# New turn orders for the two streams of an eight-core transformer decoder

## The chip, the cores and the metric
One Trainium2 chip, all 8 cores. Every core runs the same program on its own share of the batch, with nothing exchanged between them. The metric is device time in microseconds (us) of the slowest core, as the median of several runs.

## What is computed
A pre-norm decoder of 4 layers, each with a self-attention, a cross-attention and a feed-forward, each added to `x` of shape (16, 256, 128) behind a layer norm without parameters:

```python
x = x + L0_attn(layernorm(x))        # 16 heads in windows of 64 tokens
x = x + L0_xattn(layernorm(x), ctx)  # 16 heads, 64 context keys
x = x + L0_ffn(layernorm(x))         # 16 experts that choose 32 tokens each, and a shared one
x = x + L1_attn(layernorm(x))        # one head of 32, low-rank values
x = x + L1_xattn(layernorm(x), ctx, mask)
x = x + L1_ffn(layernorm(x))         # quantised to 8 bits
x = x + L2_attn(layernorm(x))        # 16 heads, 256 keys
x = x + L2_xattn(layernorm(x), ctx)  # 16 heads of 64, and a gated feed-forward
x = x + L2_ffn(layernorm(x))         # 8 experts, best 2 of each token
x = x + L3_attn(layernorm(x))        # 16 heads, 256 keys
x = x + L3_xattn(layernorm(x), ctx)
x = x + L3_ffn(layernorm(x))         # linear, and a routed low-rank part
```

## The kernel before
Each core holds two of the 16 sequences, stream 0 and stream 1 (S0 and S1 below), with buffers, four banks of PSUM and semaphores of their own. A stream goes through the sublayers L0a, L0x, L0f, L1a, L1x, L1f, L2a, L2x, L2f, L3a, L3x, L3f one after the other (a = self-attention, x = cross-attention, f = feed-forward), with a norm between two. Within a stream nearly every step waits for a step on another engine, so one stream alone leaves each engine idle much of the time; the other stream is there to fill it.

For each engine and stream a Python generator issues the instructions. It stops at each `yield`, which stands ahead of a wait. The order in which an engine takes the two streams is written out by hand in a string of digits, `ORDER`: a digit lets that stream's generator run to its next `yield` (2 is the set-up work that fills constants on VectorE and GpSimd):

```python
            for n in ORDER[kind]:
                next(programs[int(n)], END)
```

So a string says only in which order an engine's queue holds the steps of S0 and S1. The instructions, their waits and the order within a stream are the same whatever the string is. But an engine works its queue in order: a step whose wait is not yet met holds up every step behind it, those of the other stream too.

The names of steps as they are used below (sublayer, then step; the lines are those of the trace):
- Norm: `var` (VectorE, L142 and L145), `rstd` (GpSimd, L173), `xn` (VectorE, L159), `xT` (TensorE, L240), `xnT` (ScalarE, L254).
- Attention of many heads: `q`, `k` (TensorE, L337, L352), `s1` first scores (L493 or L681), `max` (VectorE, L621; L716 in L2a), `negm` (L626, L627), `qmax` (L631), `s2` second scores (TensorE, L527), `e` exponentials (ScalarE, L580; L700 in L2a), `pv` (TensorE, L543), `on` (VectorE, L644 and L645), `oT`, `y` (TensorE, L398, L404), `x` (VectorE, L649). In cross-attentions `k`, `kl`, `ks`, `vaug` prepare the context.
- L0f: `xt` (TensorE, L882), `gu` (L903), `y` (L942); its exponentials and Gelu are on ScalarE. L1a: `e` (ScalarE, L793), `x` (VectorE, L825).
- L2x: `s` (L1235), `ff` (L1255), `o` (L1264), `turn` (L1245), all TensorE. L2f: `up` (L1446), `dn` (L1433), both TensorE.
- Set-up: VectorE's `copied` (L2085, L2086) frees a chain of 13 GpSimd steps (L1980, then L1986, L1988, L1990 for each of four arrays of L1f), each waiting for the one before it.

ScalarE's Exp, Gelu and Silu each have a table of their own: in the trace an ACT_TABLE_LOAD stands where the last of these three functions that ran was another one; Copy, Identity and Relu bring none. There are 15.

Of the kernel before, what the change touches and what calls it, by code (L numbers as in the profile page):

```python
# [1584 lines left out]
def l3f_vector(nc, dve, link, K, S, L, before):  # L1585
# [38 lines left out]
    for e, r in enumerate(RANKS):  # L1624
# [26 lines left out]
END = "end"  # L1651
ORDER = dict(
    tensor=(
        "0100000100100010001001000010101111000110011000000110101001000101001101000101011101010111011101101101"
        "1101110101011010000100000111001100101111101110001100000010101000000000010001011011111010011110111001"
        "1001101110101001001010000011100100110001001001010111010110100110011101010011010101110001100100100010"
        "1111010101100011000000000111001001110010101010100001001110100011110111111011111111111111110101110001"
        "1000101000011001010000100111000010011001001100011100010100111011100101111101111001011011110100111010"
        "0000101011001101101001001000111000110111011101101110010101111000111"
    ),  # L1660
    vector=(
        "2002100010000000010011021211100111111001000202000000100000101110111011001112111011011000011001110111"
        "0001101100011100001010000110011000011000000010110111011100110011111100101001010001010100100001111011"
        "0000000000110110010101011111000110010011000111000110100111000000010101001111011111001010101101100110"
        "1011110010110011001100010111110101111011111101011001000010101000100110100000111011111011111111100000"
        "10001100110000010001101111011111111000001011010011011110101"
    ),
    scalar=(
        "0000010011110000100100000000100011111000001010111111000100000011111001110000111101111111100010110010"
        "0001011100011101011000000011010011000100000011111001101001000011110111101001001001000111010001010001"  # L1670
        "0001000111001011101011101101110011111011011100001100001111000110000000000100100011011011000000100001"
        "1101010001011111111111111111111111111110000010011111101000000000010000000000011000111111001110000011"
        "111011111111111110011011000100101011010111100001010000111100011111001101101101101"
    ),
    gpsimd=(
        "01000111000222222222221112220001110000001111110000000111111100011100011100011100011100110011"
    ))


# [566 lines left out]
```

## Time and profile before
| what | value |
|---|---|
| median of 3 runs | 417.28 us (417.13 to 417.4) |
| the profiled execution, its own time | 417.7 us |
| its span on the slowest core (core 5), first to last instruction | 415.1 us |
| spans of the 8 cores | 410.8 to 415.1 us |
| granted TensorE clock, mean of a core | 0.841 to 0.865 |
| TensorE matmuls busy, core 5 | 333.1 us of the span |
| VectorE, ScalarE, GpSimd busy, core 5 | 226.5, 188.2, 34.5 us |

The span lies 2.6 us below the time of its own execution, which is time around the instructions. No engine is busy through the whole span, so the time is set by how well the two streams' chains fit together. PE is TensorE's matmuls, DVE is VectorE, ACT is ScalarE, POOL is GpSimd. The granted clock is 1.0 at 2.4 GHz and 0.5 at 1.2 GHz.

### The profile page before, as it was taken

How to read it: one execution, taken by the hardware profiler on the slowest of the kernel's cores; microseconds unless marked ns; L12 is line 12 of the kernel's file. 1: busy time of each engine (PE TensorE's matmuls, PEld its weight loads, DVE VectorE, ACT ScalarE, POOL GpSimd, SP SyncE). 2: the span in 40 equal slices, each digit the busy share in tenths (PEclk: the TensorE clock that was granted, in tenths of full speed). 3: DMA queues.
4: the chain of work that ended last, by engine and by line, in shares of the span. 5: the costliest groups of instructions: out<-in, count | busy, mean ns of one | idle time of the engine just before them, and what ended most of it. 6: DMA issues, size and time to landing. Idle time of an engine off the chain costs nothing.

```text
span 415.1 us, 6522 instructions; the slowest of 8 cores (410.8 to 415.1 us)
## 1 busy us (share of the span) xinstructions
PE 333.1 (80%) x2570; PEld 225.5 (54%) x2570; DVE 226.5 (55%) x642; ACT 188.2 (45%) x452; POOL 34.5 (8%) x54
## 2 busy tenths in 40 slices
PE   0798876989887779848778889999998498887865
PEld 0555443446374446415427679999996243554443
DVE  6563657456545484485796572432217980166453
ACT  1222233242443434489598368546453247543410
POOL 3004810000000010000100100000000000010020
PEclk9999995589997595956976999999999756897955
DMA  7999482000000000000000000000000000000000
GB/s 184 300 339 322 136 320 87 0 3 2 0 2 2 0 2 2 0 1 2 0 0 2 1 2 0 2 0 2 2 0 2 1 2 1 2 2 0 2 0 25
DMA packets 4077, 18.14 MB, mean 44 GB/s; under 512 B 1360, under 2 KB 2384, under 8 KB 3664
## 3 DMA queue, kind: packets, MB, share of 16 engines
q1 hardware_dynamic: 4048, 17.74, 13.5%
q8 instruction: 20, 0.33, 0.3%
q14 instruction: 9, 0.07, 0.1%
HBM read 17.47 MB, written 0.26 MB: 43 GB/s over the span
## 4 chain that ended last, share of the span: by engine, by line
PE 60%; DVE 21%; ACT 10%; issue 4%; DMA 1%; SPq 1%; POOL 1%; POOLq 0%; DVEq 0%; ACTq 0%
PE ps L1433 7%; PE ps L1446 7%; DVE negm L621 5%; PE ps L543 5%; PE ps L527 4%; ACT e L700 3%; PE ps L903 2%; PE ps L1264 2%; DVE negm L716 2%; PE ps L1255 2%; PE ps L1116 2%; PE ps L506 2%; DMA mask_col_u<-in_mask_col 1%; PE ps L555 1%; PE ps L493 1%
## 5 line engine op out<-in xcount | busy, mean ns | idle before, releaser
L173 POOL TENSOR_TENSOR rstd<-mv,neg_half 128x2 f32<-128x2 f32 x24 | 17.1, 713 | 351.7 <-DVE mv L145 316.9
L621 DVE TENSOR_REDUCE negm<-ps 128x8 f32<-128x512 f32 (+2 forms) x48 | 37.4, 815 | 7.6 <-PE ps L499 2.7
L1474 ACT ACTIVATE scratch<-ps,weights_sb 128x256 f32<-128x256 f32 x64 | 26.0, 477 | 21.6 <-PE ps L1446 21.4
L1433 PE MATMUL ps<-weights_sb,scratch 128*128 128x128 f32 x256 | 33.1, 278 | 0.0
L1433 PEld LDWEIGHTS ps<-weights_sb,scratch 128*128 128x128 f32 x256 | 32.0, 191 | 1.3 <-DVE x_sb L1510 0.5
L1446 PE MATMUL ps<-xnT,weights_sb 128*128 128x256 f32 x128 | 31.3, 384 | 0.0
L580 ACT ACTIVATE e<-ps 128x512 f32<-128x512 f32 (+1 forms) x40 | 19.6, 534 | 23.4 <-PE ps L527 12.9
L700 ACT ACTIVATE e<-ps,negm 128x256 f32<-128x256 f32 x64 | 29.4, 486 | 1.6 <-DVE negm L716 1.4
L527 PE MATMUL ps<-operands 32*64 32x256 f16 (+2 forms) x192 | 24.8, 348 | 5.3 <-DVE operands L631 2.6
L1510 DVE SCALAR_TENSOR_TENSOR x_sb<-ps,gate,x_sb 128x128 f32<-128x128 f32 x32 | 9.7, 345 | 30.4 <-PE ps L1435 30.4
L1446 PEld LDWEIGHTS ps<-xnT,weights_sb 128*128 128x128 f32 x128 | 22.9, 190 | 2.5
L493 PE MATMUL ps<-operands 32*128 32x64 f16 (+2 forms) x288 | 19.8, 231 | 4.8 <-DVE operands L449 2.6
L716 DVE TENSOR_REDUCE negm<-ps 128x4 f32<-128x1024 f32 x16 | 19.3, 1220 | 6.2 <-PE ps L681 6.1
L240 PE MATMUL ps<-weights_sb,xn 128*128 128x128 f32 x48 | 11.6, 328 | 11.3 <-DVE xn L159 10.3
L254 ACT ACTIVATE xnT<-ps 128x256 f32<-128x256 f32 x22 | 8.4, 384 | 26.9 <-PE ps L240 26.8
L159 DVE TENSOR_SCALAR xn<-x_sb,mv,rstd 128x128 f32<-128x128 f32 x48 | 14.5, 343 | 8.5 <-POOL rstd L173 8.4
L493 PEld LDWEIGHTS ps<-operands 32*128 32x128 f16 (+1 forms) x288 | 12.3, 103 | 11.7 <-issue 5.3
L527 PEld LDWEIGHTS ps<-operands 32*64 32x64 f16 (+1 forms) x192 | 8.4, 121 | 18.7 <-ACT e L580 7.0
L506 PE MATMUL ps<-ident_h,nm 128*128 128x128 f16 (+1 forms) x72 | 9.1, 303 | 8.6 <-DVE nm L627 8.6
L681 PE MATMUL ps<-operands 32*128 32x256 f16 x64 | 8.0, 354 | 9.5 <-ACT e L700 7.0
L240 PEld LDWEIGHTS ps<-weights_sb,xn 128*128 128x128 f32 x48 | 5.5, 158 | 15.6 <-DMA weights_sb<-in_weights 7.4
L700 ACT ACTIVATION_READ_ACCUMULATOR e<-ps,negm 128x1 f32 x64 | 14.0, 218 | 0.0
(342 smaller groups left out, 732.6 us busy)
## 6 DMA issues: line engine op xcount, KB each, us to landing
weights_sb<-in_weights SPq DMA_DIRECT2D x1, 6536.0 KB, 25.6
weights_sb<-in_weights SPq DMA_DIRECT2D x1, 4116.0 KB, 15.2
weights_sb<-in_weights SPq DMA_DIRECT2D x1, 1890.0 KB, 30.9
weights_sb<-in_weights SPq DMA_DIRECT2D x6, 257.5 KB, 7.6
weights_sb<-in_raw SPq DMA_DIRECT2D x1, 706.0 KB, 5.3
weights_sb<-in_raw SPq DMA_DIRECT2D x1, 512.0 KB, 7.4
heads<-in_heads SPq DMA_DIRECT2D x1, 512.0 KB, 9.3
weights_sb<-in_weights SPq DMA_DIRECT2D x1, 402.0 KB, 6.1
```

The lines of the kernel that those rows point to most:

```text
L173: nc.gpsimd.tensor_tensor(S.rstd[:], S.mv[:, 0:TILES, 1], K.neg_half[:], ALU.pow).then_inc(S.G.sem, S.G.hit(L, "rstd"))
L493: ins = nc.tensor.matmul(out, S.qop[r, g * nq + t * P:][:, 0:mq], S.kop[r, g * nk:(g + 1) * nk], start=L != "L0a", stop=L not in ("L0a", " ...
L506: ins = nc.tensor.transpose(S.misc_h[:, g * nq + t * P:][:, 0:mq], S.nm[0:mq, t, g], K.ident_h[0:mq, 0:mq])
L527: ins = nc.tensor.matmul(out, S.kop[r, g * nk + k * P:][:, 0:mk], S.qop[r, g * nq:(g + 1) * nq], start=L != "L0a", stop=L != "L0a")
L543: ins = nc.tensor.matmul(out, values, S.probs((n * SLOTS + j) * kt + k)[:, i * nq:(i + 1) * nq], start=k == 0, stop=k == kt - 1)
L580: nc.scalar.activation(S.probs(u)[:, 0:cols], scores, ACT.Exp, bias=bias, scale=scale)\
L621: nc.vector.tensor_reduce(out, scores, X, ALU.max, negate=True).then_inc(V.sem, V.hit(L, "max", u))
L700: ins = nc.scalar.activation(S.e[:, bank, n * SEQ:(n + 1) * SEQ], S.bank(bank)[:, n * SEQ:(n + 1) * SEQ], ACT.Exp, bias=S.negm[:, t, g, j: ...
L716: nc.vector.tensor_reduce(out, scores, X, ALU.max, negate=True).then_inc(V.sem, V.hit(L, "max", u))
L1433: nc.tensor.matmul(out, S.scratch[:, (e % 2) * 1024 + c * SEQ + t * P:][:, 0:P], W(L, "w2")[:, (e * MOE_C + c) * P:][:, 0:P], start=c == 0 ...
L1446: ins = nc.tensor.matmul(S.bank(n % 3)[:, c * SEQ:(c + 1) * SEQ], W(L, "w1")[:, e * MOE_H + (2 * i + c) * P:][:, 0:P], S.xnT[:], start=Tru ...
L1474: ins = nc.scalar.activation(S.scratch[:, (e % 2) * 1024 + (2 * i + c) * SEQ:][:, 0:SEQ], S.bank(n % 3)[:, c * SEQ:(c + 1) * SEQ], ACT.Gel ...
```

## The change
Only the four strings are replaced. Each holds as many digits of each stream as before.

```diff
--- before.py
+++ after.py
@@ -1651,29 +1651,29 @@
 END = "end"
 ORDER = dict(
     tensor=(
-        "0100000100100010001001000010101111000110011000000110101001000101001101000101011101010111011101101101"
-        "1101110101011010000100000111001100101111101110001100000010101000000000010001011011111010011110111001"
-        "1001101110101001001010000011100100110001001001010111010110100110011101010011010101110001100100100010"
-        "1111010101100011000000000111001001110010101010100001001110100011110111111011111111111111110101110001"
-        "1000101000011001010000100111000010011001001100011100010100111011100101111101111001011011110100111010"
-        "0000101011001101101001001000111000110111011101101110010101111000111"
+        "1000000100100010001100100011010101111100110010001000011011011011100001110010011000101110110111011101"
+        "1000111000011011000100100010010110101001111110100101000010001000001100010001111100100101111010111111"
+        "0011011010010110011001000110010001100101101001011000111000010011011110001111000000110100011001010111"
+        "0010101111110100101100100000111010000001110001110000100011111011111111100110001100111011110011110001"
+        "0011000010000000101101101110000111000010011100100001010011100001111111110110110101101011110101010110"
+        "0001001011000110110011001001010110110011011011101110001110111000111"
     ),
     vector=(
-        "2002100010000000010011021211100111111001000202000000100000101110111011001112111011011000011001110111"
-        "0001101100011100001010000110011000011000000010110111011100110011111100101001010001010100100001111011"
-        "0000000000110110010101011111000110010011000111000110100111000000010101001111011111001010101101100110"
-        "1011110010110011001100010111110101111011111101011001000010101000100110100000111011111011111111100000"
-        "10001100110000010001101111011111111000001011010011011110101"
+        "2002100010000000000110102121111111111000100200021011021010100100001011111111111100000010010010101110"
+        "1010101010001101000101111000000111000000001000110110111101111111110010000000110011100111111000000011"
+        "0100001011001001001111000101010011111000101010010000110000110010010000011111111111111100011101001111"
+        "0010100111000011001111111001100111000001101010111011000001000000011100000101110101111111111111000001"
+        "10001101010000000110101111110111110000110011011001011110101"
     ),
     scalar=(
-        "0000010011110000100100000000100011111000001010111111000100000011111001110000111101111111100010110010"
-        "0001011100011101011000000011010011000100000011111001101001000011110111101001001001000111010001010001"
-        "0001000111001011101011101101110011111011011100001100001111000110000000000100100011011011000000100001"
-        "1101010001011111111111111111111111111110000010011111101000000000010000000000011000111111001110000011"
-        "111011111111111110011011000100101011010111100001010000111100011111001101101101101"
+        "0001000000111111101000000001100100001101111000011111011101110000000100110101111110101010001110010000"
+        "1000101110110011010101011000001010110000111000010100111011111111001000001100100100111100001001011100"
+        "1010101011000010000011101110110011110110110110000101010011011111000110000001100000100010001101000111"
+        "0001111111111101100110110100111111111000100000101111100010000000001000000000001111110011100111000001"
+        "111011111111111101011101000001110011111110000100000010111001110111100101111000111"
     ),
     gpsimd=(
-        "01000111000222222222221112220001110000001111110000000111111100011100011100011100011100110011"
+        "01000111000222222211122222220001110001110001110000000111111100011100011100011100011100110011"
     ))
 
 
```

What that does to the queues, read off the two sets of strings:
- VectorE: S0's L0a `on` stood ahead of S1's L0a `max.1`; now it stands behind S1's `max.1` to `max.3`, `negm` and `qmax`. S1's L0a `on`, `x`, `var` and L0x `kl` stood behind S0's L0x `max.0` to `max.3` and `negm`; now they stand ahead of S0's `max.0`, and S1's L0a `xn` and L0x `vaug` stand between S0's `max.0` and `max.1`.
- GpSimd: S1's L0a `rstd` stood behind 11 of the 13 set-up steps; now it stands behind 7.
- TensorE: S1's L0a `pv.0` stood behind S0's L0x `s1.2`; now it stands right behind S0's L0x `q`. S1 is moved up by some 2 to 15 places against S0 from there to the end of L2f. Ahead of S0's first L2f `up` stood S1's L2x up to `s.3`; now S1's L2x up to `turn.2`, which is three `ff`, two `o` and three `turn` more. From S0's L3a `q` on the queue is as before but for moves by a few places.
- ScalarE: between S0's last exponentials of L2a (`e.7`) and S1's first (`e.0`) stood seven small steps of both streams; now none. Changes of table come to 13 in place of 15: the two that go are one change from Gelu to Exp and one back, where S0's L1a met S1's L0f.

## Rows read from the trace of the kernel before
**Rows 1.** The page: the span, and the granted clock in 40 equal slices.
```profile
span 415.1 us, 6522 instructions; the slowest of 8 cores (410.8 to 415.1 us)
...
PEclk9999995589997595956976999999999756897955
```
**Rows 2.** Spans and mean granted clock of cores 0 and 5.
```profile
core 0: 410.8 us, clock 0.865
...
core 5: 415.1 us, clock 0.841
```
**Rows 3.** Stretches: length, busy PE, PEld, DVE, ACT, POOL, clock, DMA share, GB/s.
```profile
20.00:62.00 42.00, 35.34 (x326) 21.65 (x325) 23.59 (x75) 12.10 (x33) 14.34 (x16) 1.00 0.79 275
62.00:123.00 61.00, 51.27 (x420) 30.15 (x420) 34.40 (x103) 22.41 (x41) 2.09 (x3) 0.81 0.06 19
...
226.00:240.00 14.00, 10.84 (x70) 8.55 (x70) 8.65 (x27) 5.44 (x11) 1.76 (x2) 1.00 0.00 1
240.00:315.00 75.00, 75.00 (x524) 69.16 (x525) 26.31 (x87) 43.03 (x90) 1.39 (x2) 1.00 0.00 1
```
**Rows 4.** Timeline of POOL: start us, us, engine, line, operation [idle before it].
```profile
37.55 1.01 POOL L1980 TENSOR_TENSOR tmp<-tmp,half 128x4 f32<-128x4 f32 x1 [4.11 <-DVE tmp L2086]
38.64 1.94 POOL L1986 TENSOR_SCALAR weights_sb<-weights_sb 128x512 f32<-128x512 f32 x1
...
47.41 0.62 POOL L1990 TENSOR_SCALAR w2q<-weights_sb 128x512 bf16<-128x512 f32 x1
...
50.95 0.72 POOL L173 TENSOR_TENSOR rstd<-mv,neg_half 128x2 f32<-128x2 f32 x1 [1.27 <-DVE mv L145]
```
**Rows 5.** Timeline of DVE around L0a and L0x of both streams.
```profile
28.49 0.28 DVE L645 TENSOR_TENSOR on<-ps,rden 64x128 f32<-64x128 f32 x1
...
32.58 0.25 DVE L631 TENSOR_TENSOR operands<-ps,operands 128x256 f16<-128x256 f16 x1
...
37.32 0.15 DVE L2086 COPY tmp<-ps 128x4 f32<-128x4 f32 x1
...
43.28 2.48 DVE L621 TENSOR_REDUCE negm<-ps 128x8 f32<-128x512 f32 x4 [0.76 <-PE ps L493]
...
51.71 0.67 DVE L159 TENSOR_SCALAR xn<-x_sb,mv,rstd 128x128 f32<-128x128 f32 x2 [0.20 <-POOL rstd L173]
```
**Rows 6.** One stretch: S0's last L2a exponentials to S1's first (columns as in rows 3).
```profile
198.00:206.20 8.20, 5.72 (x42) 3.84 (x42) 6.09 (x17) 3.92 (x8) 0.69 (x1) 1.00 0.00 0
```
**Rows 7.** Timeline of PE: an `ff`, an `o` and a `turn` of S1's L2x.
```profile
254.85 1.03 PE L1255 MATMUL ps<-xnT,weights_sb 128*128 128x256 f32 x4
255.72 1.05 PE L1264 MATMUL ps<-weights_sb,operands 128*128 128x128 f32 x8
256.61 0.60 PE L1245 MATMUL ps<-weights_sb,e 128*128 128x128 f32 x4
```
**Rows 8.** Timeline of PE: S0's norm behind L2f, and its L3a `q`.
```profile
296.71 0.39 PE L240 MATMUL ps<-weights_sb,xn 128*128 128x128 f32 x2
...
311.81 0.65 PE L337 MATMUL ps<-xnT,weights_sb 128*128 128x256 f32 x2
```
**Rows 9.** Timelines of ACT and PE: two table loads, and the step ahead of S1's `y`.
```profile
111.92 1.28 ACT L793 ACT_TABLE_LOAD   x1
...
115.67 1.28 ACT L984 ACT_TABLE_LOAD   x1
...
119.73 0.41 PE L183 MATMUL ps<-ctxT,weights_sb 128*128 128x64 f32 x2 [0.79 <-DVE x_sb L825]
```
**Rows 10.** Timeline of PE: L0f's `xt` and `gu`, first S0's, then S1's.
```profile
77.30 3.78 PE L882 MATMUL ps<-e,xn 128*128 128x512 f32 x4
...
84.66 5.34 PE L903 MATMUL ps<-weights_sb,e 128*32 128x512 f32 x32 [0.54 <-DVE scratch L1046]
...
100.14 1.88 PE L882 MATMUL ps<-e,xn 128*128 128x512 f32 x4
...
105.85 1.92 PE L903 MATMUL ps<-weights_sb,e 128*32 128x512 f32 x16
```

## The prediction
> **What bounds the kernel now.** I read the page first. The span is 415.1 us, and the clock in its 40 slices falls to half in several places and is whole through the long stretch of L2f [rows 1]. The cores differ: the one with the clock at 0.865 takes 410.8 us, the one at 0.841 takes 415.1 us, with the same instructions [rows 2]. So 4.3 us hang on when the clock falls, and that is the first bound on what I can't work out.
>
> Next the stretches [rows 3]. From 240 to 315 us TensorE is busy all 75.00 us: there the time is the sum of its matmuls. Ahead of that it isn't: 6.66 us of 42 are free from 20 to 62 us, 9.73 of 61 up to 123, 3.16 of the 14 before 240. There the chains of the two streams set the pace, and the time goes where neither has a step ready. The new orders change no duration and no wait, so they can gain or lose only in two ways: by such free time of TensorE ahead of 240 us, and by the clock. What comes behind 315 us has the same order and should take as long as before.
>
> One more thing is to be seen at the end of the full stretch. S0 has its norm turned at 296.71 us, but its L3a starts at 311.81, since that stands behind S1's L2f in the queue [rows 8]. S0 waits some 15 us. It runs ahead of S1 by more than it can use, so a delay of S0 alone costs nothing as such; a delay of both does.
>
> **The change, part by part.**
>
> *L0a.* S0's `on` ended at 28.77 us; now it stands behind S1's `qmax`, which ended at 32.83 [rows 5]. S1's steps up to there move up too, so S0 loses between nothing and the 4.1 us between the two. S1's three `max`, `negm` and a turn on TensorE must still come first, so I take 3, near the row. S0's lead pays that, but not what hangs on S0: the set-up's `copied` stands in the queue behind S0's norm of L0a, and ended at 37.47 us [rows 5]. S1's inserted steps are partly made up before it, so I put it 1.4 us later, at 38.9, with 0 and 3 as ends.
>
> *GpSimd.* This is the step that decides my forecast. From `copied` the chain of set-up steps runs without a pause: its first starts at 37.55, and its seventh ends at 47.41 + 0.62 = 48.03 us [rows 4], 10.6 us after `copied`. S1's `rstd` now stands behind these seven. So it can't start before 38.9 + 10.6 = 49.5 us, where before it started at 50.95, having waited for its `var`, not for the chain [rows 4]. How early is `var` now? It ended at about 50.9. The work of S0 that stood ahead of it on VectorE and no longer does is four `max`, 2.48 us [rows 5], and `negm` and `qmax`, which I estimate at two more of these: 2.48 + 2 x 0.62 = 3.7 in all. That gives 47.2 us. So S1's `rstd` waits 2.3 us in GpSimd's queue for a chain that nobody needs before L1f. Behind it S1's `xn` waits at the head of VectorE's queue, and behind `xn` S0's `max.1`, which has its scores. So both streams stand. `rstd` ends at 50.2, `xn` (0.67 us) at 51.0, and S0's `max.1` starts there or later; before, its four `max` began at 43.28, the second thus at about 43.9 [rows 5]. S0 loses 7.1 us, S1 gains about 1. The cost to the whole is the time in which both stand: **+2.3 us**, between 0 (`var` is as late as the chain) and 3.8 (`var` earlier by as much again as `copied` slips).
>
> *L0f to L1f.* S1 is closer behind S0. Each takes cover from the other as before, in a nearer step. I see no sum to one side and take 0.
>
> *Table loads.* Two loads of 1.28 us go [rows 9]. The load at 111.92 only moves: one change from Gelu to Exp remains. The one at 115.67 delayed S1's L0f, but S1's `y` stood behind S0's L1x `k`, which itself waited 0.79 us for S0's `x` [rows 9]; so it was covered. I take 0; if both lay on the path the gain would be 2.56.
>
> The Trainium skill, in "ScalarE: Activation LUTs", section "What ACT_TABLE_LOAD costs", puts a switch at 2.66 us with its drain, where the row here has 1.28; by the page the two would be 5.3 us of ScalarE, and the sum, were none of it covered, lower by that.
>
> *L2a.* Between S0's last exponentials and S1's first lie 8.20 us, in which ScalarE is busy for 3.92 [rows 6]. Now the small steps come earlier and S1's block follows at once, so up to 4.28 us of ScalarE's idle time can go. But S1 can no longer start while S0 is late: S0's block, 7.1 us later than before, ends at about 205.1, and S1's start was 206.20. What is saved in the gap S0's lateness eats. I take 0, with -4.28 and +4.3 as ends (the second if S0 slips by as much again on its way).
>
> *L2x and L2f.* Three `ff`, two `o` and three `turn` of S1's L2x come ahead of S0's L2f: 3 x 1.03 + 2 x 1.05 + 3 x 0.60 = 7.0 us of TensorE [rows 7]. They leave the full stretch, which is then shorter by as much, while S0's L2f starts later by about its 7.1 us. These cancel; the ends are the 3.16 us that were free before 240 us [rows 3], filled, and the same again lost. The work of L2f itself is the same, and S0's wait of 15 us shrinks.
>
> **Sum.** +2.3 us. Against the profiled execution's own 417.7 us that is 420.0; the median of the runs stands 0.4 lower, at 417.28, so the forecast is **419.6 us**. I count 0.2% (0.8 us) as about what a measurement of this kernel can tell from no change.
>
> **The rivals.**
> 1. *The two L2a blocks pack (faster).* The place is ScalarE from S0's first L2a exponentials to S1's last; the price is the 4.28 us of idle time there [rows 6]. It decides from the point at which S0's `e.7` ends before about 202 us, that is, S0 has made up 3 of its 7.1 us between L0x and L2a, and S1's L2a scores are ready by then. Then the gap gives 4.28, less the 1.4 of `copied`: 417.3 - 2.8 = **414.5 us**. For it: S0 gets turns there that S1 took before, and TensorE is free for 9.73 us from 62 to 123 us and 3.16 ahead of 240 [rows 3]. Against it: the in-order queues above. Chance 0.38; the spread of the cores [rows 2] puts it between 412.5 and 416.4.
> 2. *The stand at 47 us brings down the clock (slower still).* The clock is whole up to 62 us and 0.81 in the next stretch, where TensorE is free for 9.73 us [rows 3]. S0's `xt` took 3.78 us there and S1's, later at the whole clock, 1.88; S0's `gu` took 5.34 us for 32 matmuls, and 16 of S1's 1.92 [rows 10]. If S1's L0f, which now comes close behind S0's, falls into the slow time too, it costs 1.90 and 5.34 - 2 x 1.92 = 1.50 more: 419.6 + 3.4 = **423.0 us**. Chance 0.12. The Trainium skill has for this, in "TensorE: Matmul & The Clock Gate", section "Part 1: The HAM clock gate", that the slow clock is the resting state and activity is what lifts it; by it a stand of both streams is the kind of place where the clock goes.
> 3. *It doesn't do what its words say, or it cancels.* The stand on GpSimd and the packing at L2a come out alike, or the cores only come closer together: **417.3 us**. Chance 0.12.
>
> **How the numbers follow.** The forecast (418.2 to 421.5 us) has 0.38, the slower rival 0.12, so slower 0.50; the first rival makes faster 0.38, the third makes no change 0.12. The range goes down to 413.0 (the gap of L2a closed whole, 417.28 - 4.28) and up to 423.0. What it leaves out is a faster case with the clock on its side as well, and the far end of rival 2: together under 2 in 10. As both signs hold much of the chance, the forecast's own range is 418.2 to 421.5.
>
> **What would show it.** Right: on GpSimd S1's first `rstd` behind L0a starts within 0.1 us of the end of the seventh set-up step, without a wait for `var`; VectorE then has a gap of 2 us or more ahead of S1's `xn`; S0's `max.1` at about 51 us; S1's first L2a exponentials within 1 us of S0's last, at 205 to 210; TensorE full for under 75 us; L3a of S0 starting some 2 us later than 311.81. Wrong: `rstd` waits for `var`; S0's last L2a exponentials end before 202 us; L3a starts before 310. The stretch from there to the end being off by more than 2 us would mean that the clock fell otherwise, which I can't place.

## The result, and the profile after

Four runs of the changed kernel take 434.94 us in the median (434.47 to 435.46), against 417.20 (416.96 to 417.40) for the kernel before: 4.2% slower, ratio 1.0424 with a 95% interval from 1.0403 to 1.0444. The prediction said 419.6, at most 423.0. The ratio rests on the executions in the fast state alone; two of the changed kernel's four count as slow, as one die was over 1% longer than the other, but their times (434.93 and 435.46 us) lie among the rest, as that of e1's slow profile does among its run's. The profiled execution took 434.47 us; its slowest core is core 6.

The page of the changed kernel, its span and the granted clock in 40 slices, and the spans and clocks of cores 5 and 6:

```profile
span 431.8 us, 6521 instructions; the slowest of 8 cores (421.9 to 431.8 us)
...
PEclk9999985579997566896579999999997556885555
```
```profile
core 5: 422.0 us, clock 0.837
core 6: 431.8 us, clock 0.799
```

Against [rows 1, 2] two things stand out. The last ten slices, which were `9756897955`, are `7556885555`. And the cores differ more: they were within 4.3 us, now one takes 431.8 us and seven take 421.9 to 424.8. In the five executions on record nearly all cores fall into three groups, near 422, near 424.5 and near 432 us, other cores each time, with one to four cores in the last group, from which the slowest always comes. In the profiled execution seven cores lose some 10 us, and one loses 17.

One reading of [rows 1, 3] has to be put right here. The `9`s at the start of PEclk and the clock of 1.00 from 20 to 62 us are not the full clock: they are time for which the trace has no clock record. On all eight cores of both kernels the first record is a rise to 1.0, at 54.0 to 61.6 us before and 55.4 to 89.0 after. Ahead of it TensorE runs at the half clock: on core 5 before, a 256-wide f16 matmul takes 0.42 us in the median there, 0.42 in later stretches at 0.5 and 0.27 at 1.0. The step of [rows 9] that takes 0.41 us at 119.73 takes 0.69 early on (timeline of PE):

```profile
31.89 0.69 PE L183 MATMUL ps<-ctxT,weights_sb 128*128 128x64 f32 x2
```

So the printed mean clocks are too high, and those of two cores can't be compared closely.

What was forecast of the steps is there. GpSimd, VectorE and ScalarE on core 5 (timelines; columns as in [rows 4, 5]):

```profile
38.33 1.01 POOL L1980 TENSOR_TENSOR tmp<-tmp,half 128x4 f32<-128x4 f32 x1 [3.05 <-DVE tmp L2086]
...
48.19 0.62 POOL L1990 TENSOR_SCALAR w2q<-weights_sb 128x512 bf16<-128x512 f32 x1
48.89 0.72 POOL L173 TENSOR_TENSOR rstd<-mv,neg_half 128x2 f32<-128x2 f32 x1
```
```profile
30.77 0.28 DVE L645 TENSOR_TENSOR on<-ps,rden 64x128 f32<-64x128 f32 x1
...
38.10 0.15 DVE L2086 COPY tmp<-ps 128x4 f32<-128x4 f32 x1
...
45.65 0.27 DVE L145 BATCH_NORM_AGGREGATE mv<-stats 128x2 f32<-128x9 f32 x2
...
49.64 0.60 DVE L159 TENSOR_SCALAR xn<-x_sb,mv,rstd 128x128 f32<-128x128 f32 x2 [2.44 <-POOL rstd L173]
...
50.64 1.89 DVE L621 TENSOR_REDUCE negm<-ps 128x8 f32<-128x512 f32 x3
```
```profile
202.69 0.48 ACT L700 ACTIVATE e<-ps,negm 128x256 f32<-128x256 f32 x1
...
203.14 0.48 ACT L700 ACTIVATE e<-ps,negm 128x256 f32<-128x256 f32 x1
```

S1's `rstd` has no idle time named ahead of it: it starts 0.08 us behind the seventh set-up step, though its `var` ended at 45.92, 2.97 us before. VectorE stands for 2.44 us ahead of S1's `xn`, and behind that S0's `max.1` starts at 50.64 in place of about 43.9 [rows 5]. The last pair of ACT rows is S0's last exponential of L2a and S1's first: no gap is left, where there were 8.20 us [rows 6].

Where the time went shows in the stretches. First two of those of [rows 3] again, on core 5, then S0's L3a `q`:

```profile
62.00:123.00 61.00, 48.95 (x404) 28.27 (x402) 32.31 (x98) 20.41 (x40) 2.11 (x3) 0.83 0.05 16
...
240.00:315.00 75.00, 72.52 (x502) 66.28 (x501) 24.95 (x86) 40.55 (x87) 2.09 (x3) 1.00 0.00 1
```
```profile
316.12 0.65 PE L337 MATMUL ps<-xnT,weights_sb 128*128 128x256 f32 x2
```

From 62 to 123 us TensorE is free for 12.05 us where it was 9.73; in the full stretch it is busy for 72.52 of 75. L3a starts at 316.12 on core 5, where it was 311.81 [rows 8]; over the eight cores it was 307.6 to 311.8 (median 310.3) and is 316.0 to 319.0 (median 318.4). In the same medians TensorE's free time ahead of L3a goes from 56.4 to 60.1 us and its busy time from 254.3 to 258.3, for the same steps: half of the 8 us is waiting, half is matmuls that take longer. Then the tail, from there to the end, in stretches (columns as in [rows 3]; clock third from the end). Core 5 before, core 5 after, core 6 after:

```profile
311.80:331.80 20.00, 12.68 (x111) 8.39 (x108) 17.56 (x28) 5.71 (x8) 0.69 (x1) 0.90 0.00 1
331.80:351.80 20.00, 17.28 (x123) 7.15 (x124) 10.26 (x13) 11.75 (x23) 0.00 (x0) 0.59 0.00 1
...
391.80:413.00 21.20, 15.24 (x58) 10.11 (x58) 10.45 (x59) 3.02 (x9) 2.12 (x3) 0.60 0.02 6
sum 101.20, PE 77.73 PEld 45.59 DVE 57.55 ACT 38.58 POOL 4.90; mean PE 15.55 PEld 9.12 DVE 11.51 ACT 7.72 POOL 0.98
```
```profile
316.10:336.10 20.00, 16.32 (x118) 10.10 (x116) 17.52 (x29) 5.71 (x8) 0.69 (x1) 0.81 0.00 1
336.10:356.10 20.00, 17.56 (x119) 6.98 (x117) 10.07 (x12) 11.78 (x23) 0.00 (x0) 0.59 0.00 1
...
396.10:419.80 23.70, 17.41 (x58) 11.90 (x58) 10.49 (x59) 2.73 (x9) 2.12 (x3) 0.52 0.02 6
sum 103.70, PE 84.00 PEld 49.03 DVE 57.43 ACT 38.54 POOL 4.90; mean PE 16.80 PEld 9.81 DVE 11.49 ACT 7.71 POOL 0.98
```
```profile
319.00:339.00 20.00, 16.44 (x111) 9.92 (x110) 16.94 (x29) 5.75 (x8) 0.69 (x1) 0.78 0.01 1
339.00:359.00 20.00, 17.85 (x117) 7.38 (x116) 10.75 (x12) 10.37 (x20) 0.00 (x0) 0.50 0.00 1
...
399.00:429.70 30.70, 23.33 (x94) 14.94 (x90) 13.08 (x68) 4.95 (x13) 2.81 (x4) 0.50 0.01 4
sum 110.70, PE 92.61 PEld 52.74 DVE 57.83 ACT 38.77 POOL 4.90; mean PE 18.52 PEld 10.55 DVE 11.57 ACT 7.75 POOL 0.98
```

VectorE and ScalarE are busy for nearly the same time in all three. TensorE has the same steps to do, but they take 77.7, 84.0 and 92.6 us: more of them run at the half clock. Its free time shrinks, from 23.5 to 19.7 and 18.1 us, but by less. So the slowest core's 16.7 us are 7.1 up to L3a (318.96 against 311.81) and 9.6 behind it.

### The profile page after: what moved, and what is told of

It reads as the page before. It is cut to its first block, busy times and chain, and to the rows that moved or that the text cites. A ratio compares the mean times of both kernels' runs of the same rounds, so it can differ in the third digit from the quotient of the medians.

```text
span 431.8 us, 6521 instructions; the slowest of 8 cores (421.9 to 431.8 us)
## 1 busy us (share of the span) xinstructions
PE 351.6 (81%) x2570; PEld 234.2 (54%) x2570; DVE 228.0 (53%) x642; ACT 184.3 (43%) x450; POOL 34.3 (8%) x54
## 4 chain that ended last, share of the span: by engine, by line
PE 58%; DVE 20%; ACT 11%; issue 4%; POOL 3%; DMA 2%; SPq 0%; POOLq 0%; DVEq 0%; ACTq 0%
PE ps L1433 7%; PE ps L1446 6%; PE ps L543 5%; DVE negm L621 5%; PE ps L527 3%; ACT e L700 3%; PE ps L404 2%; DMA x_sb<-in_x 2%; PE ps L903 2%; PE ps L493 2%; DVE negm L716 2%; PE ps L1235 2%; PE ps L240 2%; PE ps L555 1%; PE ps L1264 1%
## 5 line engine op out<-in xcount | busy, mean ns | idle before, releaser
L580 ACT ACTIVATE e<-ps 128x512 f32<-128x512 f32 (+1 forms) x40 | 19.7, 531 | 26.8 <-PE ps L527 12.8
L527 PE MATMUL ps<-operands 32*64 32x256 f16 (+2 forms) x192 | 26.6, 370 | 3.5 <-DVE operands L631 1.5
L493 PE MATMUL ps<-operands 32*128 32x64 f16 (+2 forms) x288 | 22.6, 249 | 4.2 <-DVE negm L621 2.4
L240 PE MATMUL ps<-weights_sb,xn 128*128 128x128 f32 x48 | 13.1, 365 | 15.1 <-DVE xn L159 14.7
L493 PEld LDWEIGHTS ps<-operands 32*128 32x128 f16 (+1 forms) x288 | 13.9, 110 | 14.4 <-issue 6.6
L527 PEld LDWEIGHTS ps<-operands 32*64 32x64 f16 (+1 forms) x192 | 9.3, 126 | 17.5 <-ACT e L580 5.9
L240 PEld LDWEIGHTS ps<-weights_sb,xn 128*128 128x128 f32 x48 | 6.4, 174 | 19.8 <-DVE xn L159 9.8
L337 PE MATMUL ps<-xnT,weights_sb 128*128 128x256 f32 (+1 forms) x24 | 11.5, 576 | 5.4 <-ACT xnT L254 2.5
L404 PE MATMUL ps<-weights_sb,oT 128*128 128x128 f32 (+1 forms) x44 | 14.0, 439 | 1.8 <-ACT oT L467 1.8
L587 ACT ACTIVATE operands<-ps 128x512 f32<-128x512 f32 (+2 forms) x10 | 6.2, 619 | 21.0 <-PE ps L543 21.0
```

The costliest lines, as they stand in the source:

```text
L240: ins = nc.tensor.transpose(S.bank(2)[:, t * P:(t + 1) * P], S.xn[:, t], K.ident)
L404: nc.tensor.matmul(out, S.oT[:, t * P:t * P + mq], K.w(L, "wo"), start=True, stop=False)
L493: ins = nc.tensor.matmul(out, S.qop[r, g * nq + t * P:][:, 0:mq], S.kop[r, g * nk:(g + 1) * nk], start=L != "L0a", stop=L not in ("L0a", " ...
L527: ins = nc.tensor.matmul(out, S.kop[r, g * nk + k * P:][:, 0:mk], S.qop[r, g * nq:(g + 1) * nq], start=L != "L0a", stop=L != "L0a")
L580: nc.scalar.activation(S.probs(u)[:, 0:cols], scores, ACT.Exp, bias=bias, scale=scale)\
```

## The experiments

Two numbers of each profile serve throughout: when S0's L3a `q` starts (median of eight cores; behind the repeats, where it is repeated), and the tail, from there to the end of the last computing step. "Old" and "new" are the orders of the kernels before and after. A spliced run takes each engine's queue in one order up to a cut, and the steps that are left in the other; steps, waits and data stay the same.

```
run                    us      ratio  [95%]            L3a q   tails of the eight cores
before                 417.3                           310.3   101.1 to 101.2
after                  434.9   1.0424 [1.0403 1.0444]  318.4   103.7 (7), 110.8
e1 new, old tail       431.2   1.0331 [1.0315 1.0346]  318.2   101.1 (4), 105.7 (3), 106.6
e2 old, new tail       419.5   1.0067 [1.0047 1.0087]  309.2   103.6 to 103.8
e3 new L0 only         425.1   1.0178 [1.0152 1.0205]  316.7   101.0 to 101.2
e4 rstd behind five    433.9   1.0390 [1.0372 1.0409]  315.1   103.7 to 103.8 (6), 109.9, 110.8
e5 five more q         424.3   1.0170 [1.0151 1.0188]  312.3   105.7 (8)
e6 ten more q          427.0   1.0231 [1.0213 1.0249]  313.5   106.7 to 106.9
e7 new middle          433.8   1.0387 [1.0358 1.0416]  322.8   101.1 to 101.2 (6), 103.2, 106.8
e8 new to L2a          431.8   1.0342 [1.0324 1.0361]  319.1   101.9 to 108.4
e9 new to L2a's start  430.7   1.0340 [1.0295 1.0386]  319.0   101.1 (2), 106.0 (5), 107.0
e10 e9 with e4         428.5   1.0246 [1.0167 1.0324]  315.8   101.1 (4), 106.0 (3), 107.0
e11 new L2a only       430.7   1.0333 [1.0286 1.0379]  317.4   101.0 to 107.1
e12 e4 to L1x          422.4   1.0136 [1.0091 1.0181]  314.1   101.2 (8)
e13 new tail, five q   428.7   1.0264 [1.0244 1.0284]  312.9   109.8 (8)
e14 L0, queue part     424.0   1.0141 [1.0107 1.0175]  314.2   101.1 to 101.2
e15 L0, on part        418.8   1.0032 [1.0021 1.0043]  309.9   101.0 to 101.2
e16 e14, scores first  425.1   1.0207 [1.0162 1.0252]  315.7   101.1 to 101.3
e17 e4, scores first   438.3   1.0500 [1.0453 1.0547]  321.6   103.7 (5), 109.6 to 110.8 (3)
```

The median start of L3a of two executions with the same front differs by up to 1.5 us (309.2 in e2, 310.7 in e13 ahead of its repeats), so less than that is not read from it. The profile is of one execution, and its time can lie off the median of its run: by 2.6 us in e14 (421.4 against 424.0), by 1.5 in e16.

### The tail: its order, or the moment at which it starts

e1, new front and old tail:
```diff
-new order
+new order for the first 385 steps of TensorE (339 VectorE, 335 ScalarE, 75 GpSimd: to S0's L3a), then old
```


> The changed orders up to S0's L3a, the old orders from there on. Theory A, the order of the tail matters: from S0's L3a q to the last instruction it is 101.1 us on every core, as in the kernel before, in place of 103.7 (seven cores) and 110.75 (one core) of the changed kernel; L3a still starts at 316 to 319, so the time is about 319.0 + 101.1 + 4.7 = 424.8. Theory B, the tail suffers only from the time at which it is reached, whatever its order: tails of 103.7 to 110.75 stay, and the time is 434 to 435.

e2, the other way round:
```diff
-old order
+old order for the first 392 steps of TensorE (342, 339, 75: to S0's L3a), then new
```


> The other way round: the old orders up to S0's L3a, the new ones from there on. Theory A: L3a starts at 307.6 to 311.8 as before, the tail takes 103.7 or on some core 110.75: 417.2 + 2.6 = 419.8, or up to 426.9. Theory B, only the time of arrival counts: 417.2, with tails of 101.1.

Neither theory holds alone. e2 says that the new order of the tail costs 2.6 us on every core (103.7 against 101.1), as A has it. But e1 shows that the old order doesn't bring 101.1 back: four cores have it, the others 105.7 to 106.6, and the time is 431, not 425. So the old tail too has more than one length. To move it with its order unchanged, S0's `q` was repeated ahead of itself (e5; e6 has 10 in place of 5):
```diff
     pe.wait_ge(A.sem, A.at(before, "xnT"))
+    if L == "L3a" and not AHEAD:
+        AHEAD.append(L)
+        for _ in range(5):
+            nc.tensor.matmul(S.bank(2)[:, 0:nq], W(L, "wq"), S.xnT[:, 0:nq], start=True, stop=True)
     nc.tensor.matmul(S.bank(2)[:, 0:nq], W(L, "wq"), S.xnT[:, 0:nq], ...
```


> The kernel before, with S0's L3a q run five times more ahead of itself: TensorE stays busy and the whole tail starts about 1.1 us later (an estimate from the 0.22 us from one to the next of the ff matmuls of the same width). Theory A, the tail has two lengths by where the clock falls lie against it (101.1 on most cores, 105.7 on four cores of the run with the changed front and the old tail): some cores go from 101.1 to about 105.7, and the time is 417.3 + 1.1 + 4.6 = 423 if this shift is enough, else 418.4. Theory B, the length hangs on the front's history and not on the start of the tail: 418.4 on every count.

> The same with ten more: about 2.2 us later. Theory A: 417.3 + 2.2 = 419.5 where the falls stay in their places against the tail, about 424 where they move. Theory B: 419.5. One of the two (five or ten) should show the longer tail if A holds, as the falls came between 7.8 and 17.2 us behind L3a's q so far, and 16.0 is the short case.

The estimate of the shift was half of the truth: the timeline of PE in e5 (core 1; the lines stand seven further down here) shows the five as ten instructions, and `q` 2.22 us behind the first of them.
```profile
312.57 2.38 PE L343 MATMUL ps<-xnT,weights_sb 128*128 128x256 f32 x10
314.79 0.59 PE L344 MATMUL ps<-xnT,weights_sb 128*128 128x256 f32 x2
```
Theory A stands. A shift of 2.2 us makes the old tail 105.7 on all eight cores, one of 4.4 us makes it 106.8; counted from `q`, behind the repeats, the work is unchanged. In the clock records of the kernel before the first fall comes 15.8 to 16.1 us behind `q` on every core; in e5 17.2 to 17.3, in e6 8.0 to 8.3. The 2.2 us of delay cost 6.9 in all, 4.6 of them in the tail.

The repeats also keep TensorE busy for 2.2 us more, but the longer tail doesn't need them: in e10, without repeats, the first fall lies 15.9 us behind `q` on the four cores with 101.1, 17.6 to 17.7 on the three with 106.0, and 8.5 on the one with 107.0; e1 has the like (15.9, 17.2, 7.9 for 101.1, 105.7, 106.6). So the length goes with the place of the falls; the first isn't all of it, as two cores of e8 have it at 16.4 and tails of 101.9 and 108.4. It doesn't go with the start in us: e3 starts the old tail at 314.2 to 319.3 us, 6.4 later in the median, and has 101.0 to 101.2 on every core, with the first fall again 15.8 to 16.1 us behind `q`. And the same with the new tail on the old front, e13:
```diff
-old order, S0's L3a q once, then new
+old order, S0's L3a q five times more, then new
```


> Old orders up to S0's L3a, S0's L3a q run five times more ahead of itself (2.2 us of TensorE, as measured before), then the new tail. Without the shift this pair gave a tail of 103.7 on every core and 419.5 us. Theory A, the changed kernel's worst core (tail 110.75) is the new tail met at another place of the clock: some or all cores go to about 110.75, time 419.5 + 2.2 + 7.0 = 428.7. Rival, that core's long tail hangs on the late front in another way: tails of 103.7, time 421.7.

The tail is long on all eight cores, as A has it, at 109.7 to 109.9 where 110.75 was forecast; that the time of 428.69 us is the forecast one to the digit is luck. Stretches of the tail of e13, core 2:
```profile
314.60:334.60 20.00, 16.10 (x119) 10.09 (x117) 17.12 (x28) 5.71 (x8) 0.70 (x1) 0.85 0.00 1
334.60:354.60 20.00, 17.85 (x113) 7.04 (x114) 9.78 (x11) 11.34 (x22) 0.00 (x0) 0.50 0.00 1
...
394.60:424.40 29.80, 22.46 (x86) 14.44 (x85) 13.05 (x68) 4.27 (x12) 2.82 (x4) 0.50 0.01 4
sum 109.80, PE 91.38 PEld 52.06 DVE 57.02 ACT 38.73 POOL 4.90; mean PE 18.28 PEld 10.41 DVE 11.40 ACT 7.75 POOL 0.98
```
As on the changed kernel's core 6 the clock is 0.50 in the second and in the last stretch, here behind the old front. It isn't the same case, though: the first fall comes 13.6 to 13.9 us behind `q` here, as on e4's core with 109.9, and 7.8 on core 6 and on e4's core with 110.8. The shift makes the new tail 6.1 us longer (109.8 against 103.7); a tail of 110.75 came up in e4 and e17 too, but the one shift that was run on the new tail didn't give it.

The Trainium skill says in "TensorE: Matmul & The Clock Gate", section "Part 1: The HAM clock gate", that the gate's watch runs freely and doesn't restart with a kernel, so that the moment of a change hangs on where the work falls in it. e5 agrees: the tail was moved by 2.2 us, and the first fall didn't keep its distance from `q` (16 us before, 17.2 here).

### The front: L0, or L2a and what is behind it

e3, only L0 new:
```diff
-old order
+new order for the first 74 steps of TensorE (67, 58, 28: what starts in 54 us), then old
```


> The changed orders for what starts in the first 54 us (L0a, the stand of both streams on GpSimd and VectorE, S0's first scores of L0x), the old orders from there on. Theory A, the stand is what the front loses by: S0's max.1 at 51 as in the changed kernel, S0's L3a 5 to 7 us later than the 307.6 to 311.8 of before, time 422 to 424. Rival, the front loses in L2a to L2f, where S1's work was put ahead of S0's: the lateness of S0 is mostly swallowed by its 15 us in hand, time 417 to 419.5.

e4, the changed kernel with one string edited:
```diff
-        "01000111000222222211122222220001
+        "01000111000222221112222222220001
```


> The changed kernel with one thing put back: on GpSimd S1's L0a rstd stands behind 5 set-up steps in place of 7. It then starts as its var ends, about 46.8 in place of 49.5, and S0's max.1 at 48.4 in place of 51.0. Theory A, the stand goes through to the end: 2.7 us less, 432.2. Rival, the front's loss is set later and the stand is covered: 434.9 still. If the clock's falls move with it, the tail's 103.7 or 110.75 on the cores will change their numbers, and the time can go by up to 7 us either way.

e3 gives theory A: L0 alone costs 7.4 us (1.0178), and L3a is 6.4 late, with all that follows old. In e4 the stand on GpSimd is gone, as the timeline of POOL (core 0) shows: `rstd` follows the fifth step, at 46.36.
```profile
44.35 1.93 POOL L1986 TENSOR_SCALAR weights_sb<-weights_sb 128x512 f32<-128x512 f32 x1
46.36 0.72 POOL L173 TENSOR_TENSOR rstd<-mv,neg_half 128x2 f32<-128x2 f32 x1
```
L3a comes 3.3 us earlier in the median (315.1 against 318.4), near what `rstd` had waited (2.97 on core 5). The time falls by 1.1 only, as two cores have the long tail, 109.9 and 110.8, and one of them is the slowest.

e7, e8 and e9 try the later stages:
```diff
-old order
+old order for the first 78 steps of TensorE (67, 61, 28), then new to S0's L3a, then old
```


> Old orders for what starts in the first 54 us, the changed orders from there to S0's L3a, old orders for the tail. Theory A, the front's loss comes from L0 alone (that alone gave +7.8): S0's L3a starts at 307 to 312, time 414 to 418. Rival, the middle (L2a's packed block, S1's L2x ahead of S0's L2f) loses of itself: 420 to 425.


```diff
-new order
+new order for the first 284 steps of TensorE (253, 244, 63: through S1's last L2a exponentials), then old
```


> The changed orders up to S1's last exponentials of L2a (what starts in the first 227 us), the old orders from there on: against the run with the changed orders up to L3a and the old tail (431.2) only the order of L2x and L2f is put back. Theory A, that order cancels as forecast: 431 again. Rival, S1's 7.0 us of L2x ahead of S0's L2f only make S0 later: S0's first L2f up at about 248 in place of 252 to 256, and up to 4 us less. The other way, 3 us more, if they filled idle time.


```diff
-new order
+new order for the first 224 steps of TensorE (190, 188, 57: to S0's L2a q), then old
```


> The changed orders up to S0's L2a q, the old orders from there on (the packed exponentials of L2a undone with all behind them). Measured so far: when TensorE has done the first 120 us of its work at full clock, the changed kernel stands only 0.5 us behind the kernel before, 20 us of work later 9.3. Theory A, the packed L2a blocks lose it: S0's L3a at 309 to 313, and with a tail of 101.1 to 106.9 the time is 417 to 424. Rival B, S1 has used up its work of L1f ahead of S0's block, so that no order covers it any more: L3a stays at 316 to 319, time 424 to 431.

e8 against e1, which differ only in L2x and L2f: L3a at 319.1 and 318.2. The order there cancels within what can be read. e9 against e1, which differ from L2a on: 319.0 and 318.2, Rival B. In e9 the gap between the two blocks of exponentials is back (8.2 us on each core), and S1's last exponentials end at 231.4 in the median, in e1 at 225.1. Closing the gap thus brings S1's block 6.3 us forward, and L3a less than 1. Why it gains nothing shows on the two kernels themselves: from S0's first L2a exponentials to S1's last, and from there to L3a, core 5 before and after:
```profile
177.70:223.35 45.65, 33.73 (x161) 18.68 (x162) 35.09 (x62) 39.61 (x151) 1.95 (x3) 0.69 0.00 1
223.35:311.80 88.45, 85.08 (x584) 77.00 (x583) 34.11 (x110) 49.26 (x101) 3.15 (x4) 0.99 0.00 1
```
```profile
183.50:222.80 39.30, 26.21 (x116) 11.51 (x115) 29.20 (x47) 35.62 (x140) 1.39 (x2) 0.65 0.00 0
222.80:316.10 93.30, 89.25 (x600) 79.92 (x599) 37.49 (x117) 49.90 (x104) 2.78 (x4) 0.98 0.00 1
```
The two blocks take 6.35 us less, but TensorE does 7.5 us less in them (33.73 to 26.21), and the stretch behind, which is TensorE's sum, is 4.85 us longer. ScalarE's gap was time in which TensorE worked.

e7 fell outside both forecasts: 433.8, L3a at 322.8. S0's L2a exponentials start at 190.8 (before: 176.2). I take it that behind the old L0 the new queues wait for steps of S1 that come later there, but no run shows that by itself. e11 has the same lateness and so can't speak for the packing itself: with the new order only from L2a on, S0's first exponentials start at 185.9. What a stage costs thus hangs on the order ahead of it: the new order from L0f to L2f adds 1.7 us to L3a behind the new L0 (318.4 against 316.7) and 12.5 behind the old one (322.8 against 310.3).
```diff
-old order
+old order for the first 219 steps of TensorE (182, 181, 53: to S0's L2a q), then new to L3a, then old
```


> The old orders up to S0's L2a q, the changed ones from there to S0's L3a, the old tail. Theory A, the new order of L2a loses of itself: L3a some 5 to 9 us later than the 307 to 312 of before, time 424 to 431. Rival B, it loses only behind the new front, where S1 has little left to do: L3a at 307 to 312, or up to 4.3 us earlier with the gap of L2a closed; 413 to 418.

Two more splices have e4's string in the first part, e10 up to the cut of e9, e12 up to S0's L1x `q`:
```diff
-new order with rstd behind seven, to S0's L2a q (e9)
+new order with rstd behind five, to S0's L2a q (e10), to S0's L1x q (e12); then old
```


> The same, with S1's rstd behind five set-up steps in place of seven in the first part. Theory A: the first part stood 2.6 us ahead of the kernel before at 120 us of work, so L3a at 306 to 310 and, if the tail keeps 101.1, 414.5: faster than before; with the longer tail of 105.7 to 106.9 about 420. Rival B: L3a at 314 to 317, 421 to 428.

> The changed orders with rstd behind five up to S0's L1x q, the old orders from there on. At 90 us of TensorE's work this front is 3.0 us behind the kernel before, at 120 it is 2.6 ahead. Theory A, the gain between comes from the new order of L1a to L1f: then it is missing here, L3a at 311 to 315, time 420 to 422 with the tail of 101.1. Rival, the old order makes it up as well: L3a at 307 to 311, 414 to 418.

e10's L3a is 3.2 us earlier than e9's, which confirms e4's 3.3 with another rest; but at 315.8 it is Rival B's, not the 306 to 310 of A. e12 is A's, 422.4, with L3a at 314.1. e9 to e12 were built on a count of TensorE's work, each matmul at its duration at full clock: by that the new front had drawn level with the old one at 120 us. It was no gain, I take it because the new order does work of S1 ahead of L2a that the old one does beside S0's exponentials.

### What in L0 costs it

e14 has the part with the stand, e15 the part with S0's late `on`:
```diff
-old order
+e14: old for the first 50 steps of TensorE (45, 40, 12: 38 us), new up to 54 us, then old
+e15: new for the first 52 steps of TensorE (44, 42, 11: 38 us), then old
```


> Of the changed L0 only what starts between 38 and 54 us (S1's rstd behind seven set-up steps, S1's on to xn ahead of S0's scores on VectorE), the old orders before and behind it. The whole changed L0 gave +7.8 us (425.1). Theory A, the stand of both streams at 47 to 50 us is most of it: S1's rstd waits for the seventh set-up step, time 421 to 424. Rival, the lateness of S0's on is the larger part: 418 to 420.

> The other part alone: the changed orders for what starts in the first 38.3 us (S0's on behind S1's max.1 to max.3, negm and qmax), the old orders from there on. By the prediction's step the 2.4 us by which S0's x is late cost nothing (S0's lead pays them): 417.3, or 418.7 with the 1.4 of copied. Rival, S0's lead pays nothing at this place, as VectorE's queue holds S1 behind S0's scores: 419.5 to 420.5.

1.3 us for the `on` part (0.0032 x 417.6), which is what the prediction had for `copied`; 5.9 for the queue part (0.0141 x 417.6). Together 7.2, against 7.4 for both at once. In e14 `rstd` waits only some 1.5 us for the chain, since `copied` is as early as before; S0's `max.1`, at 49.6 in the median, is 5.8 later than the 43.8 of before. In e15 it is 1.5 later, in e3 7.3. By the medians of the runs the whole loses about what S0 loses in these three: 5.8 to 5.9, 1.5 to 1.3, 7.3 to 7.4. But the profiled execution of e14, from which its 5.8 is read, is itself only 3.7 us slower than the profiled one of before, so for e14 the match may be chance. To test that, S0's scores were put back ahead of S1's `xn`:
```diff
-VectorE: S1 xn, vaug, then S0 max.1 to negm, S1 ql, S0 qmax
+VectorE: S0 max.1 to qmax, then S1 xn, vaug, ql
-TensorE: S1 xT, q, then S0 mT, s2.0 to s2.3      (ScalarE: S0 e.0, e.1 likewise)
+TensorE: S0 mT, s2.0 to s2.3, then S1 xT, q
```


> The run with only the queue part of L0 changed (424.0 us; S0's L3a at 313.0 to 315.4), and in it S0's L0x put ahead again of S1's xn, and of what hangs on that: on VectorE max.1 to qmax, on TensorE up to s2.3, on ScalarE the first two exponentials. S1's rstd stays behind seven set-up steps. Theory A, the cost is that S0 stands behind S1's xn: S0's max.1 at about 47.5 in place of 49.5, S0's L3a about 2 us earlier, time 421 to 422. Rival, the cost is S1's wait on GpSimd itself: no change, 424, or more, as S1 now comes later.

> The changed kernel with rstd behind five (433.9 us; S0's L3a at 313.6 to 317.5) and the same edit. Theory A: S0 goes on at about 47.5 in place of 48.5, S0's L3a about 1 us earlier, the slowest core at 432.9 if it keeps the tail of 110.75, and about 426 if no core meets that tail. Rival: no change, 433 to 434.

Theory A falls in this form. S0's `max.1` came to 47.2, 2.4 earlier than in e14, but L3a came no earlier (315.7 against 314.2), and e17 is the slowest kernel of all, with L3a at 321.6 against e4's 315.1. Timeline of DVE in e16 (core 4):
```profile
51.84 0.59 DVE L159 TENSOR_SCALAR xn<-x_sb,mv,rstd 128x128 f32<-128x128 f32 x2
```
S1's `xn` now starts at 51.84, where in e14 it started at 48.87 on this core: S0's later scores and `qmax` hold it up as `xn` had held them. That is only where it stood before (51.71 on core 5 [rows 5]), and S0's `max.1` is 3.4 us later than before, yet the whole loses 8.0 us.

Two more numbers of these profiles narrow it down without settling it. In e3, e14 and e16 TensorE's free time ahead of L3a is 61.2, 59.9 and 61.8 us in place of 56.4, its busy time 255.8, 254.3 and 254.3 in place of 254.3: the loss is mostly waiting. And its clock rises for the first time at 64 to 90 us in these three, where it was 54 to 62 before. Whether the late rise makes the chains longer or only follows from them wasn't tried.

## Why the prediction was wrong

Its direction was right, and so were the steps that it foresaw on GpSimd and VectorE. What they cost was not, and more than half of the loss on the slowest core lies where it had put nothing: 2.3 us were forecast, 17.7 measured by the medians. By its own steps:

- **L0a.** `on` was 2.3 us later on core 5 (3 predicted), `copied` 0.8 (1.4). "S0's lead pays that" cost what was kept for `copied`: e15 has 1.3 us.
- **GpSimd, the deciding step.** `rstd` behind the chain, VectorE's gap and S0's `max.1` were all as predicted, and the stand's share is 3.2 to 3.3 us at L3a (e4, e10), where 2.3 stood. What failed is the sentence "the cost to the whole is the time in which both stand", and under it "a delay of S0 alone costs nothing as such". The queue part of L0 costs 5.9 us with some 1.5 us of stand. S0's 7 us of lateness were to be paid from its 15 us of waiting ahead of L3a; that wait was never drawn on. In e3 (timeline of PE, core 0) it is still there:
```profile
299.26 0.39 PE L240 MATMUL ps<-weights_sb,xn 128*128 128x128 f32 x2
...
314.36 0.65 PE L337 MATMUL ps<-xnT,weights_sb 128*128 128x256 f32 x2
```
  From the end of the norm's turn to `q` that is 14.7 us, as on every core before and of every spliced run with the old order of L2f; with the new order it is 3.5 on every core, however late the streams are. It is set by what the queue holds between the two, not by S0's lead. And in e3 nearly all steps of VectorE and ScalarE from 60 us on, S1's as well as S0's, come 6 to 7 us later than before: the lateness had reached both streams by then.
- **L0f to L1f, 0.** With L0 new and the rest old, L3a is at 316.7; with all up to L3a new, at 318.4 and 318.2. Behind the new L0 that is at most 1.7 us for this and the three steps below together; behind the old L0 the same orders cost 12.5 (e7), so this 1.7 is no price of these steps by themselves.
- **Table loads, 0.** From 88.95 to 229.91 us only one load is left (ACT, core 5):
```profile
88.95 1.28 ACT L974 ACT_TABLE_LOAD   x1 [1.22 <-DVE scratch L1046]
116.16 1.28 ACT L793 ACT_TABLE_LOAD   x1
229.91 1.28 ACT L1311 ACT_TABLE_LOAD   x1
```
  No gain shows in that stretch; by itself it wasn't tried.
- **L2a, 0.** Right as a number (e9 against e1), but for another reason than the one given: the gap did close, and S1's block came 6.3 us earlier for it, but that was worth nothing at L3a, since TensorE's work moved behind it. The first rival, 414.5, is gone with that; its condition (S0's last exponentials before 202 us) wasn't met on any core either.
- **L2x and L2f, 0.** Right within 1.5 us: e8 against e1.
- **"What comes behind 315 us has the same order and should take as long as before."** This is the step that failed most. Its order was not quite the same, and that costs 2.6 us of tail on every core (e2). And it takes as long only if the clock falls at the same place of it: 7.0 us more on the slowest core, where the first fall comes 7.8 us behind `q`; e13 gets 6.1 of such lengthening by a shift of 2.2 us.
- **The second rival.** Its premise "the clock is whole up to 62 us" doesn't hold: the clock rises for the first time at 54.0 to 61.6 us, and the stand at 47 us lies ahead of that. The rival had the clock fall on S1's L0f; there `gu` takes 3.64 us for 32 matmuls on core 5, at a granted clock of 1.00 (S0's 32 took 5.34 [rows 10], at 0.68), and it fell behind 315 instead.

For the slowest core: 7.1 (up to L3a) + 2.6 (order of the tail) + 7.0 (the clock in it) = 16.7 us of span. The last two are one way to count: behind the 2.2 us of repeats the order is worth 4.1 (e13 against e5). Of the 7.1, the new L0 alone makes most (e3: 6.4 in the medians), though the stages don't simply add up (e7). What in L0 makes the 5.9 us of the queue part beyond the stand stays open: e16 and e17 show that it isn't S0's place in VectorE's queue alone. No run is faster than the kernel before.

## What to carry to other kernels

A wait far downstream is not a reserve because it is long: here it was 14.7 us with one order of the queue and 3.5 with another, whatever the lateness. Before it goes into a sum as slack, look whether the other stream, tied in through the same queues, becomes late as well. Closing a gap of an engine gains nothing if TensorE used the gap for work that then has to be done behind it. And a stretch that was left alone has no fixed time if the clock falls in it: delay it by a known 2 us before you put "as before" into a sum.

## What the runs showed of the hardware

I had not expected the old tail's 101.1 us to be one of several lengths: it was 101.1 to 101.2 on all eight cores, and 105.7 on all eight after 2.2 us more of busy TensorE. Nor that an execution's eight cores, all with the same instructions, would split into groups 10 us apart (422 and 432): the ends differ by where the half clock falls, and in each of the five executions of the changed kernel at least one core was of the last group.

TensorE starts at the half clock and stays there until the first record of its clock, 54 to 62 us into the kernel before and up to 100 us in e7, where the page prints the full clock.
